# Seven-by-seven attention convolution: sums that read PSUM, six places for transposed x, low parts moved ahead in the half pass

**Trace summary.** The page is one execution under the profiler, slowest core; times in us unless marked ns, Lnnn a source line. Parts: engine busy times, 40 slices in busy tenths (PEclk is TensorE's granted clock), DMA queues, the critical chain, the costliest instruction groups (busy, mean ns, idle before and its releaser), DMA issues.

```text
span 992.5 us, 13740 instructions
## 1 busy us (share of the span) xinstructions
PE 859.1 (87%) x5084; PEld 805.3 (81%) x5084; DVE 691.4 (70%) x907; ACT 378.0 (38%) x655; POOL 350.5 (35%) x272
## 2 busy tenths in 40 slices
PE   5988977999899979988998998999677569969992
PEld 5888977899889979988998998999566557758881
DVE  4786784986788679678777869865643464149993
ACT  1332212334334433433443333443433484151358
POOL 3757582663355256245435525621200000023000
PEclk9999997999999989999998999999867779979997
DMA  9700519749667884965987495593987994000199
GB/s 281 237 1 2 102 46 197 168 122 245 130 172 179 167 198 106 235 130 144 211 164 202 97 215 125 132 236 92 226 192 202 218 378 167 1 1 0 66 395 386
DMA packets 261850, 162.91 MB, mean 164 GB/s; under 512 B 203817, under 2 KB 244762, under 8 KB 259226
## 3 DMA queue, kind: packets, MB, share of 16 engines
q1 hardware_dynamic: 253082, 145.27, 57.6%
q10 hardware_dynamic: 8704, 16.78, 5.5%
HBM read 103.41 MB, written 53.97 MB: 159 GB/s over the span
## 4 chain that ended last, share of the span: by engine, by line
PE 48%; DVE 27%; issue 8%; ACT 7%; DMA 5%; POOL 3%; ACTq 0%; SPq 0%; DVEq 0%; POOLq 0%
PE ps L829 13%; PE ps L831 13%; PE ps L830 13%; DVE stats L1378 4%; DVE xbuf L1142 3%; PE ps L898 3%; DVE x_lo L1055 2%; PE ps L907 2%; DVE whole L1122 2%; ACT y L821 2%; PE ps L936 2%; DMA out<-y 2%; DVE xT_lo L1055 2%; DVE wsum L1095 2%; DVE logit L1212 2%
## 5 line engine op out<-in xcount | busy, mean ns | idle before, releaser
L829 PE MATMUL ps<-w_hi,ring 128*128 128x336 f32 x832 | 282.5, 340 | 11.9 <-POOL w_lo L602 4.3
L574 POOL TENSOR_TENSOR ring<-whole,ring 128x576 fp32r<-128x576 f32 x112 | 177.9, 1592 | 287.3 <-ACT ring L652 287.3
L831 PE MATMUL ps<-w_hi,ring 128*128 128x336 f32 x832 | 269.2, 324 | 0.0
L830 PE MATMUL ps<-w_lo,ring 128*128 128x336 f32 x832 | 268.1, 322 | 0.0
L829 PEld LDWEIGHTS ps<-w_hi,ring 128*128 128x128 f32 x832 | 163.3, 196 | 13.4 <-issue 10.7
L830 PEld LDWEIGHTS ps<-w_lo,ring 128*128 128x128 f32 x832 | 162.9, 196 | 0.0
L831 PEld LDWEIGHTS ps<-w_hi,ring 128*128 128x128 f32 x832 | 161.9, 195 | 0.0
L652 ACT ACTIVATE ring<-whole 128x576 fp32r<-128x576 f32 x112 | 85.6, 772 | 122.7 <-POOL whole L569 85.7
L829 PE MATMUL ps<-band_hi,xT_hi 128*128 128x224 f32 (+2 forms) x320 | 99.0, 309 | 31.0 <-DVE xT_lo L1055 28.9
L652 ACT ACTIVATE band_hi<-ps 128x320 fp32r<-128x320 f32 (+1 forms) x128 | 53.3, 416 | 131.2 <-PE ps L898 123.5
L1055 DVE TENSOR_TENSOR band_lo<-ps,band_hi 128x320 fp32r<-128x320 f32 (+1 forms) x128 | 57.7, 455 | 64.7 <-ACT band_hi L652 64.6
(11 more groups left out here) (132 smaller groups left out, 1453.7 us busy)
## 6 DMA issues: line engine op xcount, KB each, us to landing
xq<-in_x SPq DMA_DIRECT2D x128, 256.0 KB, 5.2
raw<-bands SPq DMA_DIRECT2D x32, 768.0 KB, 7.1
xbuf<-in_x SPq DMA_DIRECT2D x16, 1024.0 KB, 9.0
x_dram<-x ACTq DMA_DIRECT2D x32, 512.0 KB, 4.2
x1in<-x_dram SPq DMA_DIRECT2D x8, 2048.0 KB, 17.0
out<-y SPq DMA_DIRECT2D x16, 1024.0 KB, 4.5
bands<-wide SPq DMA_DIRECT2D x32, 398.0 KB, 6.1
w1raw<-in_L_conv_w SPq DMA_DIRECT2D x2, 3136.0 KB, 12.6
```

The source lines that it names most:

```text
L574: pool.tensor_tensor(split(k, 1), positions(whole[:, k % TBUFS, :], 0, 2), split(k, 0).bitcast(F32), ALU.subtract).then_inc(sig_lo_done, 1)
L829: pe.matmul(dst, l_hi, r_hi_, start=first, stop=False, **kw)
L830: pe.matmul(dst, l_hi, r_lo_, start=False, stop=False, **kw)
L831: return pe.matmul(dst, l_lo, r_hi_, start=False, stop=last, **kw)
```

**Timings so far.**

- median of 3 runs: 1000.38 us (988.56 to 1002.95)
- profiled execution, its own time: 994.54 us
- profiled execution, span: 992.5 us
- mean granted TensorE clock: 0.934
- TensorE matmuls busy: 859.1 us, 87%
- VectorE busy: 691.4 us, 70%
- ScalarE busy: 378.0 us, 38%
- GpSimd busy: 350.5 us, 35%
- chain that ended last: TensorE 48%, VectorE 27%, issue 8%, ScalarE 7%, DMA 5%

**Computes.**

```python
# x: (4, 256, 64, 64) f32
k = conv(x, w1, dilation 2, pad 6) + b1       # 256 -> 128 channels, 7x7
k = conv(k, w2, 1x1) + b2                     # 128 -> 49
attn = softmax(k, axis=1)                     # over the 49 taps
x1 = einsum('bkchw,bkhw->bchw', shifts(x), attn)   # weighted sum over the 7x7 window
h = relu(bn(conv1x1(x1)))                     # layer 1, 256 -> 64
h = relu(bn(conv3x3(h)))
out = relu(bn(conv1x1(h)) + x1)
```

**Change tried.**

- `combine`: the HALF1 point's sums are read from PSUM by VectorE four times, straight into the four `logit` columns, and the MHALF point's likewise; before, ScalarE copied HALF1 scaled to `me`, VectorE formed an even and an odd part from it and MHALF, and added these in four sums from SBUF. 17 steps a pair in place of 15.
- `x_lo`: the low part of x1 subtracts from `psX` (PSUM) and not from the SBUF copy. TensorE's first window sum into `psX` waits for it.
- softmax: the maximum is taken with a row of zeros by a second reduction, the exponential of the zero logit is made by ScalarE from the maximum with scale -1, and the other exponentials by a second instruction.
- `xT_hi` and `xT_lo` have six places, not four; the fourth pair of tiles of an image is copied in part 12, not after the last part.
- VectorE's order in a half pass: low parts ahead of `combine` in each part, `x_lo(image, 0)` in part 12, not 13; `a_of` and `b_of` of the second channel block one or two parts earlier.

```diff
-            point = (ONE, MINUS, MINUS, TWO, TWO, TWO, TWO, MHALF, MHALF, None, None, None, None, ZERO, INF)[i]
+            point = (ONE, MINUS, MINUS, TWO, TWO, TWO, TWO, HALF1, HALF1, HALF1, HALF1, MHALF, MHALF, MHALF, MHALF, ZERO, INF)[i]
...
+                    y, factor = ((i - C_HALF, 16 / 9 / 2 ** (i - C_HALF)) if i < C_MHALF else
+                                 (i - C_MHALF, 16 / 15 / (-2) ** (i - C_MHALF)) if i < C_ZERO else
+                                 (0, -2.0) if i == C_ZERO else (3, 1.0))
+                    dst = src = logit[:, y, :]
...
 # softmax
-                dve.tensor_scalar(m, m, 0.0, None, ALU.max).then_inc(max_done, 1)
+                dve.tensor_reduce(smx[:, 1, :], both, AX_X, ALU.max).then_inc(max_done, 1)
-                dve.tensor_scalar(probs[:, :, :, 0], m, -1.0, None, ALU.mult).then_inc(sub_done, 1)
...
-                act.activation(probs[:, :, :, :], probs[:, :, :, :], ACT.Exp).then_inc(exp_done, 1)
+                act.activation(probs[:, :, :, 0], smx[:, 1, :].rearrange("p (w r) -> p w r", r=4), ACT.Exp, scale=-1.0).then_inc(exp_done, 1)
+                act.activation(probs[:, :, :, 1:KK], probs[:, :, :, 1:KK], ACT.Exp).then_inc(exp_done, 1)
...
 # low part of x1, on VectorE; and the window sum, on TensorE
-                    minus(x1_lo[:, cb, :], x1[:, cb, :], x1_hi[:, cb, :].bitcast(F32)).then_inc(x1_lo_done, 1)
+                    minus(x1_lo[:, cb, :], psX[cb], x1_hi[:, cb, :].bitcast(F32)).then_inc(x1_lo_done, 1)
...
                 if first and (g or h):
+                    pe.wait_ge(x1_lo_done, 4 * g + 2 * h)
                     pe.wait_ge(x1_done, 4 * g + 2 * h)
...
 # places of transposed x
-        xT_hi = sb(l0b, "xT_hi", [P, 4, C], F32R)
+        xT_hi = sb(l0b, "xT_hi", [P, XT_SLOTS, C], F32R)        # XT_SLOTS = 6
+        def wait_xT(eng, g, pt):
+            before = NT * g + 2 * pt + 1 - XT_SLOTS
+            if before >= 0:
+                eng.wait_ge(unit_done, len(UNITS) * (before // NT) + last_unit(before % NT) + 1)
...
 # VectorE's half pass
-                combos = ({10: (C_ONE,), 12: (C_SUM, C_DIFF), 13: (C_TWO, C_TWO + 1)} if q % 2 == 0 else
-                          {0: (C_TWO + 2, C_TWO + 3), 6: (C_EVEN, C_ODD), 8: (C_HALF, C_HALF + 1),
-                           10: (C_HALF + 2, C_HALF + 3), 12: (C_ZERO,)})
+                combos = ({10: (C_ONE,), 12: (C_SUM, C_DIFF)} if q % 2 == 0 else
+                          {0: (C_TWO, C_TWO + 1), 2: (C_TWO + 2, C_TWO + 3), 4: (C_HALF, C_HALF + 1, C_HALF + 2), 6: (C_HALF + 3,),
+                           8: (C_MHALF, C_MHALF + 1), 10: (C_MHALF + 2, C_MHALF + 3), 12: (C_ZERO,)})
...
-                    if conv is not None:
-                        for i in combos.get(part, ()):
-                            combine(conv, i)
...
-                    if part == 13 and image is not None:
+                    if part == 12 and image is not None:
                         x_lo(image, 0)
+                        xT(image, 3)
+                    if conv is not None:
+                        for i in combos.get(part, ()):
+                            combine(conv, i)
...
-                        if q % 2 == 0 and conv and part in (1, 3):
-                            (a_of if part == 1 else b_of)(2 * conv + 1)
...
+                        if q % 2 == 1 and conv + 1 < PAIRS and part == 13:
+                            a_of(2 * conv + 3)
+                        if q % 2 == 0 and conv and part == 1:
+                            b_of(2 * conv + 1)
                 if image is not None:
-                    xT(image, 3)
                     bandlo(image, 7)
```

More of the change, by code:

```diff
@@ L71 @@
 XBUFS = 3
+XT_SLOTS = 6
 TBUFS = 2
@@ L111, in signals @@
     return sum((chunk_of(i)[1] in BY_POOL) == mine for i in range(k + 1))
-(C_ONE, C_SUM, C_DIFF, C_TWO), C_EVEN, C_ODD, C_HALF, C_ZERO, C_INF, COMBOS = range(4), 7, 8, 9, 13, 14, 15
+(C_ONE, C_SUM, C_DIFF, C_TWO), C_HALF, C_MHALF, C_ZERO, C_INF, COMBOS = range(4), 7, 11, 15, 16, 17
 def build(nc, x, w1, b1, w2, b2, v1, g1, c1, v2, g2, c2, v3, g3, c3, out):
@@ L161, in build @@
         inside = sb(l0r, "inside", [P, 4, K])
-        smx = sb(l0r, "smx", [P, 2, 16])
+        smx = sb(l0r, "smx", [P, 3, 16])
         w2T = sb(l0r, "w2T", [P, KP])
@@ L178, in build @@
         xq = sb(l0b, "xq", [P, 2, CB, 8, W])
-        xT_hi = sb(l0b, "xT_hi", [P, 4, C], F32R)
-        xT_lo = sb(l0b, "xT_lo", [P, 4, C], F32R)
+        xT_hi = sb(l0b, "xT_hi", [P, XT_SLOTS, C], F32R)
+        xT_lo = sb(l0b, "xT_lo", [P, XT_SLOTS, C], F32R)
         band_hi = sb(l0b, "band_hi", [P, 4, WIN, SW], F32R)
@@ L234, in build @@
         max_done, sub_done, exp_done = sem("max_done"), sem("sub_done"), sem("exp_done")
-        norm_done, probs_done, half_done = sem("norm_done"), sem("probs_done"), sem("half_done")
+        norm_done, probs_done = sem("norm_done"), sem("probs_done")
         scattered, raw_loaded = sem("scattered"), [sem("raw_loaded0"), sem("raw_loaded1")]
@@ L346, in take_bank, with xT_at @@
             return turn_bank(kind, g, i)
+        def xT_at(g, t):
+            return (NT * g + t) % XT_SLOTS
+        def wait_xT(eng, g, pt):
+            before = NT * g + 2 * pt + 1 - XT_SLOTS
+            if before >= 0:
+                eng.wait_ge(unit_done, len(UNITS) * (before // NT) + last_unit(before % NT) + 1)
         def h1_part(h1, i, a):
@@ L539, in _ @@
         def _(pool):
-            for t in (ident[:, :], gavg[:, :], up[:, :, :], dn[:, :, :]):
+            for t in (ident[:, :], gavg[:, :], up[:, :, :], dn[:, :, :], smx[:, :, :]):
                 pool.memset(t, 0.0).then_inc(consts, 1)
@@ L547, in _ @@
             pool.memset(xbuf[:, :, SH * XC:XLEN], 0.0).then_inc(consts, 1)
-            pool.wait_ge(consts, 10)
+            pool.wait_ge(consts, 11)
             puts = [(ident[:, :], 1.0, 0), (gavg[:, :], 0.5, 0), (gavg[:, :], 0.5, 64), (gavg[:, :], 0.5, -64)]
@@ L656, in _ @@
                 copy(v1pack[:, kb, 0:MID1], psXT[:, kb * MID1:(kb + 1) * MID1]).then_inc(v1_hi_done, 1)
-            act.wait_ge(consts, 10)
+            act.wait_ge(consts, 11)
             def sig_hi(k):
@@ L710, in xT @@
                 act.wait_ge(xt_done, 4 * g + pt + 1)
-                wait_slot(act, g, 2 * pt + 1)
-                copy(xT_hi[:, 2 * pt % 4:2 * pt % 4 + 2, :], turn_bank("x", g, pt).rearrange("p (t c) -> p t c", c=C)
+                wait_xT(act, g, pt)
+                copy(xT_hi[:, xT_at(g, 2 * pt):xT_at(g, 2 * pt) + 2, :], turn_bank("x", g, pt).rearrange("p (t c) -> p t c", c=C)
                      ).then_inc(xT_hi_done, 1)
@@ L741, in half @@
                         x_out(tail, 1)
-                    if part == 4 and q % 2 == 1 and conv is not None:
-                        half_product(conv)
                     if image is not None:
@@ L923, in unit @@
                     mm = mm3(psX[cb][:, (lo - HR * h) * SW:(hi - HR * h) * SW],
-                             xT_hi[:, t % 4, cols], xT_lo[:, t % 4, cols],
+                             xT_hi[:, xT_at(g, t), cols], xT_lo[:, xT_at(g, t), cols],
                              band_hi[:, t % 4, win, :], band_lo[:, t % 4, win, :],
@@ L1055, in minus @@
                 return dve.tensor_tensor(dst, a, b, ALU.subtract)
-            dve.wait_ge(consts, 10)
+            dve.wait_ge(consts, 11)
             dve.wait_ge(masked, 4)
@@ L1180, in combine @@
             def combine(s, i):
-                point = (ONE, MINUS, MINUS, TWO, TWO, TWO, TWO, MHALF, MHALF, None, None, None, None, ZERO, INF)[i]
+                point = (ONE, MINUS, MINUS, TWO, TWO, TWO, TWO, HALF1, HALF1, HALF1, HALF1, MHALF, MHALF, MHALF, MHALF, ZERO, INF)[i]
+                dve.wait_ge(chunk_done, chunk_at(s, point, CB - 1) + 1)
                 if s or i:
                     dve.wait_ge(comb_done, COMBOS * s + i)
-                if i == C_ONE and s >= 1:
+                if i == C_ONE and s:
@@ L1186, in combine @@
                     dve.wait_ge(probs_done, s)
                 if i == C_TWO and s:
[L1188 to L1193, removed]
-                else:
[L1195 to L1202, removed]
+                    dve.wait_ge(sub_done, s)
@@ new lines, in combine @@
+                m = bank(BANKS[point])
+                if i < C_TWO:
+                    dst, src, factor = {C_ONE: (me[:, :], bias[:, :], -2 / 3), C_SUM: (mo[:, :], me[:, :], -2 / 9),
+                                        C_DIFF: (me[:, :], me[:, :], 2 / 9)}[i]
+                elif i < C_HALF:
+                    y = i - C_TWO
+                    dst, src, factor = logit[:, y, :], (me if y % 2 else mo)[:, :], 2 / 45 * 2 ** y
+                else:
+                    y, factor = ((i - C_HALF, 16 / 9 / 2 ** (i - C_HALF)) if i < C_MHALF else
+                                 (i - C_MHALF, 16 / 15 / (-2) ** (i - C_MHALF)) if i < C_ZERO else
+                                 (0, -2.0) if i == C_ZERO else (3, 1.0))
+                    dst = src = logit[:, y, :]
```

(12 more changed lines are left out.)

17 lines of the change are left out of this document (5 added, 12 removed).

**After the run.** The edit saved 3.4% of the run time.

The changed kernel takes 962.89 us (median of 4 executions, 961.44 to 963.42) where the kernel before takes 999.31 us (988.56 to 1002.95) on the same chip. The ratio is 0.9659, 95% interval 0.9606 to 0.9713: 36 us less. The profiled executions took 962.82 and 994.54 us, so the two traces have to explain 32 of the 36 us; the profile of before caught one of its quicker executions.

The account below looks back on a forecast made before the run. The prediction took TensorE, with gaps that VectorE ends, to bound the kernel. Its terms, 19 + 8 + 2 - 4 = 25 us off 1000.38, gave 975 us, range 957 to 993.

Parts of the forecast that it names:

- Faster by over 2%: Outcome class of the whole kernel's time: chance 0.60, against 0.36 for within 2% and 0.04 for slower.
- What bounds it: TensorE, busy 552.22 of 611 us; VectorE ends its gaps, the largest by transposed x's low part: 28.9 us, 15 times.
- Why that low part was late: Fourth copy of a half overwrites places the window sum just issued still reads; six places win back 19 of 28.9 us.
- Shorter VectorE steps: x1 low part from PSUM: 0.31 us less, 64 times, 20 us; softmax about 1 us less in each of 8 pairs.
- The 8 us: TensorE's other waits for VectorE, 12.8 and 6.8 us, shrink by some 8 us together as VectorE gets shorter.
- The output sums: On VectorE, four SBUF sums and two PSUM ones are traded for eight PSUM ones: about even.
- The clock: Higher TensorE clock in the closed gaps: 2 us gained.
- The new wait: First window sum of the lower half also waits for the x1 low part, after four ScalarE copies: 4 us lost.
- The gap terms: TensorE's gaps: 19 us from transposed x's low part, 8 us from other VectorE waits, less 4 us for the added wait.
- The strongest way to a slower kernel: VectorE stands at x1's low part before freeing the convolution's bank; TensorE waits 2 us more in 16 halves: about 1030 us.

**Why the prediction was right in its direction and size, and where its reasons missed.**

**The main cause.** The kernel gained 36 us (ratio 0.966) mainly because VectorE, which works in program order, makes the low parts that TensorE waits for earlier. TensorE's gaps in the convolution stage fell from 52.0 to 30.6 us, and of these 21.4 us the waits for low parts are 16.6 us (33.2 to 16.6 us). The clock rose from 0.96 to 0.99 of full speed, which took 12.5 us off TensorE's busy time for the same 3843 matmuls. Three parts of the change are nearly the whole of it: put into the kernel before, low parts first, six places for transposed x and output sums from PSUM together gave 966.0 us against 995.9 us. Six places alone gained nothing (1001.9 us against 996.0 us). For low parts first alone no gain can be stated: three executions took 1009 to 1017 us and one 989.2 us, against 996.0 us. The new sums alone were not tried. Taken out of the changed kernel one at a time, the order cost 23 us, the places 15 us, the new sums 12 us. So with any one of the three missing the rest of the change still gained 11 to 21 us by its ratio, and the full gain needs all three. The costs add up to 50 us, more than the 36 us there are, so the parts overlap.

**Point by point.**

- *Time.* 975 us was forecast with a range of 957 to 993; 962.9 us was measured, 36 us less in place of 25. Faster by over 2% was held the likeliest.
- *What bounds it.* TensorE with gaps that VectorE ends, the largest for the low part of transposed x, 28.9 us: this held. That wait fell to 8.6 us, by 20.3 us where 19 us were forecast, but not for the reason given.
- *Why that low part was late: this step failed.* The forecast said that it is the fourth copy of a half, which must wait until the window sum just issued has read the four places. In the convolution stage of the kernel before, 15.0 of the 26.1 us of this wait (five gaps of 3.0 us) belong to the third copy, which waited for no place: VectorE came to it behind a 3.65 us step on `xbuf` and two sums of 0.65 and 1.73 us. Only 9.2 us belong to the fourth. Its place was free at 275.3 us, when ScalarE wrote the high part, and VectorE came at 280.1 us: it had stood 2.98 us at an output sum whose matmuls were not done, and had then made the x1 low part (1.28 us) and signals of 2.00 and 2.55 us. With six places alone TensorE waited 2.5 us for the low band behind instead, and nothing was gained. The places do matter once the order is new: with four of them in the changed kernel 15 us came back. A wait that names a buffer's writer doesn't say that the buffer was short.
- *The order of sums and low parts* was priced only inside other terms, and as a risk. It is the part whose removal costs most: with the sums put first again the kernel took 986.0 us. Of the 20.7 us of gaps that came back, 12.3 us are the window sum's new wait for the x1 low part, which the change itself had added.
- *Shorter VectorE steps.* The forecast took 20 us off the x1 low part, about 1 us off each softmax, and from that 8 us off the other two waits for VectorE. The size of the step was right (60.1 us from SBUF, 41.1 us from PSUM), its worth was not: with that one step reading SBUF again the kernel took 963.3 us against 962.9 us. The 8 us did not come: the two waits, 12.8 and 6.8 us, together with the low band's new one, grew to 22.8 us. The output sums, called about even, cost 12 us when they were put back with their old sources and parts: two of them lie ahead of the third copy and take 1.40 us from PSUM in place of 2.38 us from SBUF.
- *The clock: the size missed.* 2 us were forecast and 12.5 us of busy time measured, which is about the 11 us by which the whole forecast was short. One 3.0 us gap was followed by a 4 us stretch at 0.57, in which 19 matmuls were done where up to 31 fit.
- *The new wait* of the window sum for the x1 low part, forecast at 4 us, costs 2.2 us, all behind the convolution stage, but 12.3 us within it once the sums stand ahead of that low part.
- *Sum.* The gap terms were 19 + 8 - 4 = 23 us, and 21.4 us were measured in the convolution stage. That the total is near is luck: 16.6 us of it are low parts, the rest is in waits that the forecast did not name, and the 8 us have the wrong sign.
- *The strongest way to a slower kernel* was VectorE standing at the x1 low part ahead of a sum that frees a bank. TensorE's waits for output sums stayed at 5.2 us in the whole stage (5.3 us before), so it didn't come.

What stays open: what brings a fall of the clock. Before and after suggest the long gaps, but with the sums put first again TensorE had 51.3 us of gaps, five of them 2.4 to 2.5 us long, and its clock stayed at 0.99, while a 2.0 us gap of the kernel before was followed by 0.71. So the 12.5 us are measured, and their cause is only argued. It is open too why low parts first alone leaves the executions so far apart (989 to 1017 us). The trace of the one of 1011.0 us shows both a pair of 81.7 us and later ones of 88.7 us, in which VectorE's SBUF reads are long; that was not isolated. Nor were the softmax steps tried by themselves; with the x1 low part's source and its wait they are what separates 966.0 us (the three parts in the kernel before) from 960.6 us (the changed kernel with the old places of `a_of` and `b_of`).

**What to carry to other kernels.**

On an engine that works in program order, look for the instruction that waits longest at its head, and ask what ready work stands behind it and who needs that. Put what the bottleneck engine waits for ahead of what waits for the bottleneck engine. A buffer made deeper pays only if the copy into it is also reached earlier, so test such parts both alone and by taking them out: here each cost 12 to 23 us when taken out, while the places alone gained nothing and the order alone nothing that could be stated. A gap on TensorE that is followed by a stretch at a low clock is worth more than its own length.

**What the runs showed of the hardware.**

- *VectorE's subtraction with two SBUF inputs varied, with one from PSUM it didn't.* The 128x512 subtraction for the x1 low part took 673 to 1907 ns from SBUF (median 684) and 673 to 698 ns from PSUM (median 681) over the 64 of each. The Trainium skill (GPSIMD Engine Reference, "Key points") says that GpSimd shares its SBUF interfaces with VectorE, with contention for VectorE instructions that have two SBUF inputs. The traces agree: of VectorE's 128x576 signal steps between 160 and 640 us of the kernel before, the 16 that lay wholly within GpSimd's work took 1.64 to 2.55 us and the 39 without any took 0.74 to 0.77 us. DMA is not the cause: six of the 16 had a DMA share of 0.00, and the 39 had up to 1.40.
- *Gaps of one length aren't followed by one clock.* In the kernel before, gaps of 2.99 and 2.01 us were followed by stretches of 4 us at 0.57 and 0.71. With the sums put first again, five gaps of 2.4 to 2.5 us were followed by none under 0.98. Of the 1.45 to 1.5 us gaps none in the changed kernel was followed by a fall, but two were in the kernel with the x1 low part from SBUF (0.76 and 0.81 behind 340.43 us, 0.57 behind 419.80 us), and three in the one with the old places of `a_of` and `b_of`.
- *A fall is partly bought back.* In the kernel with the x1 low part from SBUF, behind 340.43 us, the next gap shrank from 1.55 to 0.16 us, and the pair took 79.4 us in place of 79.2 us.
- *Fewer falls, less spread.* The executions of before lie between 988.56 and 1002.95 us (1.5%), those after between 961.44 and 963.42 us (0.2%). That the falls of the clock are the source of the spread was not tested.
